# Attention inside a four-layer kernel: split fp32r products against plain fp32 matmuls

## What was changed

Scores, probabilities times values, and the output projection each become one matmul on fp32 operands in place of `product` with its three matmuls on halves. The operands (qT, kT, V, PT, OT, wo) exist once, as fp32; ScalarE's copies write them and VectorE's subtractions for their low halves are gone, with their semaphores. V is copied straight from the projection's PSUM bank, so that rows of keys alone are kept beside it. The projections to q, k and v keep `product`, as do the other layers.

```diff
-        qT = pair("qT", [P, 2, REP, S])
-        kT = pair("kT", [P, 2, KEYS])
-        V = pair("V", [P, 4, 2, 2, HD])
+        qT = sb("qT", [P, 2, REP, S], F32)
+        kT = sb("kT", [P, 2, KEYS], F32)
+        V = sb("V", [P, 4, 2, 2, HD], F32)
...
-                at_least(act, s["v_lo"], n - 1)
+                at_least(act, s["pv_done"], (g - 3) * 2)
+                kv_of = two[1][:].rearrange("p (c m n) -> p c m n", c=2, m=2)
+                act.activation(V[:, b % 4, :, j, :], kv_of[:, :, 1, :], ACT.Copy).then_inc(s["v_copied"], 1)
                 act.activation(qs[:, j], two[0][:], ACT.Copy).then_inc(s["q_copied"], 1)
-                act.activation(ks[:, j], two[1][:], ACT.Copy).then_inc(s["copied"], 1)
...
-                product(pe, out[:, 0:keys], both(qT, ALL, b % 2, h, slice(j * P, j * P + P)),
-                        both(kT, ALL, b % 2, slice(0, keys)), True, False, shared=True)
+                pe.matmul(out[:, 0:keys], qT[:, b % 2, h, j * P:j * P + P], kT[:, b % 2, 0:keys],
+                          start=True, stop=False, skip_group_check=True)
...
-                at_least(pe, s["pT_hi"], u - 1)
-                at_least(pe, s["pT_lo"], u - 1)
+                at_least(pe, s["pT_ready"], u - 1)
...
-                    ins = product(pe, out[:, :, at], both(V, ALL, b % 4, kt // 2, kt % 2),
-                                  both(PT, ALL, half, kt, ALL, at), kt == 0, kt == 3, shared=True)
+                    ins = pe.matmul(out[:, :, at], V[:, b % 4, kt // 2, kt % 2], PT[:, half, kt, :, at],
+                                    start=kt == 0, stop=kt == 3, skip_group_check=True)
...
-                    ins = product(pe, banks[7][:, j * D:j * D + D], both(OT, ALL, h, slice(j * P, j * P + P)),
-                                  both(wo, ALL, slice(h * D, h * D + D)), j == 0 and h == 0, h == REP - 1,
-                                  shared=True)
+                    ins = pe.matmul(banks[7][:, j * D:j * D + D], OT[:, h, j * P:j * P + P],
+                                    wo[:, h * D:h * D + D], start=j == 0 and h == 0, stop=h == REP - 1,
+                                    skip_group_check=True)
...
-            def pT_lo(g, n):
-                u, j, kt = g * UNITS + n, n % 2, keys_of(n % 2) // P
-                v.wait_ge(s["pT_hi"], u + 1)
-                at = (ALL, n // 4, slice(0, kt), n // 2 % 2, slice(j * P, j * P + P))
-                v.tensor_tensor(PT[1][at], banks[2 + j][:, 0:kt * P].rearrange("p (k n) -> p k n", k=kt),
-                                f32(PT[0][at]), ALU.subtract).then_inc(s["pT_lo"], 1)
...
-                if n and lies(g):
-                    pT_lo(g, n - 1)
```

More of the change, by code:

```diff
@@ L867, in attention @@
         raw, raw_o, w = weights.raw, weights.raw_o, weights.w
-        wo = pair("c_wo", [P, WO])
+        wo = sb("c_wo", [P, WO], F32)
         cos, sin, headnorm = weights.cos, weights.sin, weights.headnorm
@@ L875, in attention @@
         qs = sb("q_rows", [P, 2, NQ], F32)
-        ks = sb("kv_rows", [P, 2, 4 * HD], F32)
+        ks = sb("k_rows", [P, 2, 2 * HD], F32)
         sq = sb("squares", [P, NQ + 2 * HD], F32)
@@ L891, in attention @@
         probs = sb("probs", [P, 2, KEYS], F32)
-        PT = pair("PT", [P, 2, 4, 2, S])
-        OT = pair("OT", [P, REP, S])
+        PT = sb("PT", [P, 2, 4, 2, S], F32)
+        OT = sb("OT", [P, REP, S], F32)
         def heads(eng, step, own=None, per=0):
@@ L904, in heads @@
                 step(GROUPS + n // UNITS, n // UNITS, n % UNITS, KV)
-        names = """wo_hi wo_lo constants power_set projected q_copied copied squared sums_done
+        names = """wo_copied constants power_set projected q_copied copied squared sums_done
             means_done r_ready roped rope_added qk_ready
-            qk_turned qkT_hi qkT_lo v_hi v_lo scores_ready negmax_done bias_ready exp_done rtotal_done
-            probs_ready p_turned pT_hi pT_lo pv_done oT_hi oT_lo out_half_done out_done out_added"""
+            qk_turned qkT_copied v_copied scores_ready negmax_done bias_ready exp_done rtotal_done
+            probs_ready p_turned pT_ready pv_done oT_copied out_half_done out_done out_added"""
         s = {n: sem("c_" + n) for n in names.split()}
@@ L929, in rope @@
             for src, at, table, m in ((qs[:, j], slice(0, NQ), 0, REP),
-                                      (ks[:, j, 2 * HD:3 * HD], slice(NQ, NQ + HD), 1, 1)):
+                                      (ks[:, j, HD:2 * HD], slice(NQ, NQ + HD), 1, 1)):
                 a, o1, o2 = heads(src), heads(t1[:, at]), heads(t2[:, at])
@@ L944, in _ @@
                 sp.dma_start(raw[:], one(dram["wqkv"])).then_inc(s["w_loaded"], 16)
-                sp.wait_ge(s["wo_lo"], kv)
+                sp.wait_ge(s["wo_copied"], kv)
                 sp.dma_start(raw_o[:], one(dram["wo"])).then_inc(s["wo_loaded"], 16)
@@ L963, in squares @@
                 p.tensor_tensor(sq[:, 0:NQ], qs[:, j], qs[:, j], ALU.mult).then_inc(s["squared"], 1)
-                kk = ks[:, j].rearrange("p (c n) -> p c n", c=2)[:, :, 0:HD]
-                p.tensor_tensor(sq[:, NQ:].rearrange("p (c n) -> p c n", c=2), kk, kk,
-                                ALU.mult).then_inc(s["squared"], 1)
+                p.tensor_tensor(sq[:, NQ:], ks[:, j], ks[:, j], ALU.mult).then_inc(s["squared"], 1)
             def inverse_root(g, b, j):
@@ L999, in split_hi, with copy_wo, copy @@
                 act.activation(w[0][:, at], raw[:, at], ACT.Copy).then_inc(s["w_hi"], 1)
-            def split_wo_hi(kv):
+            def copy_wo(kv):
                 act.wait_ge(s["wo_loaded"], kv * 16 + 16)
                 at_least(act, s["out_done"], kv * B)
-                act.activation(wo[0][:], raw_o[:], ACT.Copy).then_inc(s["wo_hi"], 1)
-            def copy(g, j, two=banks[4:6]):
+                act.activation(wo[:], raw_o[:], ACT.Copy).then_inc(s["wo_copied"], 1)
+            def copy(g, b, j, two=banks[4:6]):
                 n = g * 2 + j
@@ L1016, in v_hi @@
[L1016 to L1022, removed]
+                act.activation(ks[:, j].rearrange("p (c n) -> p c n", c=2), kv_of[:, :, 0, :],
+                               ACT.Copy).then_inc(s["copied"], 1)
@@ L1023, in qkT_hi, with qkT_copy @@
+            def qkT_copy(g, b, j):
                 act.wait_ge(s["qk_turned"], g * 2 + j + 1)
                 at_least(act, s["scores_ready"], (g - 1) * UNITS)
-                act.activation(qT[0][:, b % 2, :, j * P:j * P + P],
-                               banks[4][:].rearrange("p (h n) -> p h n", h=REP), ACT.Copy).then_inc(s["qkT_hi"], 1)
-                act.activation(kT[0][:, b % 2, :].rearrange("p (c n) -> p c n", c=2)[:, :, j * P:j * P + P],
+                act.activation(qT[:, b % 2, :, j * P:j * P + P],
+                               banks[4][:].rearrange("p (h n) -> p h n", h=REP), ACT.Copy).then_inc(s["qkT_copied"], 1)
+                act.activation(kT[:, b % 2, :].rearrange("p (c n) -> p c n", c=2)[:, :, j * P:j * P + P],
@@ L1028, in qkT_hi, with oT_copy @@
                                banks[5][:, 0:2 * P].rearrange("p (c n) -> p c n", c=2),
-                               ACT.Copy).then_inc(s["qkT_hi"], 1)
-            def oT_hi(g, half):
+                               ACT.Copy).then_inc(s["qkT_copied"], 1)
+            def oT_copy(g, half):
                 act.wait_ge(s["pv_done"], g * 2 + half + 1)
                 at_least(act, s["out_done"] if half else s["out_half_done"], g)
-                act.activation(OT[0][:, 2 * half:2 * half + 2, :], banks[6][:].rearrange("p (h n) -> p h n", h=2),
-                               ACT.Copy).then_inc(s["oT_hi"], 1)
+                act.activation(OT[:, 2 * half:2 * half + 2, :], banks[6][:].rearrange("p (h n) -> p h n", h=2),
+                               ACT.Copy).then_inc(s["oT_copied"], 1)
@@ L1052, in divide, with pT_copy @@
                                scale=rtotal[:, slot:slot + 1]).then_inc(s["probs_ready"], 1)
-            def pT_hi(g, n):
+            def pT_copy(g, n):
                 u, j, kt = g * UNITS + n, n % 2, keys_of(n % 2) // P
@@ L1057, in pT_hi @@
                 at_least(act, s["pv_done"], g * 2 + n // 4 - 1)
-                act.activation(PT[0][:, n // 4, 0:kt, n // 2 % 2, j * P:j * P + P],
+                act.activation(PT[:, n // 4, 0:kt, n // 2 % 2, j * P:j * P + P],
                                banks[2 + j][:, 0:kt * P].rearrange("p (k n) -> p k n", k=kt),
-                               ACT.Copy).then_inc(s["pT_hi"], 1)
-            copy(0, 0)
+                               ACT.Copy).then_inc(s["pT_ready"], 1)
+            copy(0, 0, 0)
             norm.scalar_hi(act, 1)
[L1064 to L1070, removed]
+            copy(0, 0, 1, first_banks[0, 1])
+            copy(1, 1, 0, first_banks[1, 0])
+            qkT_copy(0, 0, 0)
+            qkT_copy(0, 0, 1)
+            copy(1, 1, 1, first_banks[1, 1])
             exp(0, 0, 0)
@@ L1079, in step @@
                     if lies(g - 1):
```

(68 more changed lines are left out.)

## The program it belongs to

```python
q, k = rms_norm(q, q_norm_w), rms_norm(k, k_norm_w)
...
k_full = jnp.concatenate([k_ctx, k], axis=1)
...
scores = jnp.einsum('blhd,bmhd->bhlm', q, k_full) * scale + mask
probs = jax.nn.softmax(scores, axis=-1)
out = jnp.einsum('bhlm,bmhd->blhd', probs, v_full)
out = out.reshape(B, L, NUM_HEADS * HEAD_DIM)
return out @ wo
```

## Baseline

| | before |
|---|---|
| median of 3 runs | 926.83 us (924.64 to 933.23) |
| profiled execution, its span | 933.9 us, 931.8 us |
| PE / PEld busy | 827.5 us (89%) / 710.9 us (76%) |
| DVE / ACT / POOL busy | 748.7 us (80%) / 534.5 us (57%) / 352.4 us (38%) |
| DVE, low half of the probabilities (L1336, 128 times) | 78.9 us |
| mean granted TensorE clock | 0.948 |

### One profiled run, no edit

How to read it: one execution, slowest core, us unless ns; L and a number is a source line. 1 busy time by engine, 2 the same in 40 slices (tenths; PEclk the granted TensorE clock), 3 DMA queues, 4 the chain that set the end, 5 groups by cost and what they waited for, 6 DMA issues and landing times. The chain is left out here.

```text
span 931.8 us, 16551 instructions
## 1 busy us (share of the span) xinstructions
PE 827.5 (89%) x5183; PEld 710.9 (76%) x5183; DVE 748.7 (80%) x1584; ACT 534.5 (57%) x1079; POOL 352.4 (38%) x404
## 2 busy tenths in 40 slices
PE   4898999999668989998898999999985899999995
PEld 3776788888556867877776777777763699999995
DVE  5775888888888998898987988889877578888882
ACT  2113332222246877777676877767773177777772
POOL 2100222223344555455445455445300334444422
PEclk9898999999779999999999999999999599999998
DMA  6001011110100010000100100000006378798832
GB/s 215 1 1 34 18 51 51 51 51 1 45 1 1 24 46 1 1 18 8 46 1 2 40 0 0 1 1 1 1 2 224 119 223 229 184 265 223 226 75 23
DMA packets 24251, 58.36 MB, mean 63 GB/s; under 512 B 5160, under 2 KB 11696, under 8 KB 23664
## 3 DMA queue, kind: packets, MB, share of 16 engines
q1 hardware_dynamic: 18128, 48.56, 15.7%
q0 software_dynamic: 5760, 7.87, 5.5%
q10 hardware_dynamic: 288, 1.05, 0.4%
HBM read 51.43 MB, written 6.03 MB: 62 GB/s over the span
## 5 line engine op out<-in xcount | busy, mean ns | idle before, releaser
L1058 ACT ACTIVATE PT_hi<-bank 128x384 fp32r<-128x384 f32 (+1 forms) x128 | 70.2, 548 | 83.1 <-PE bank L1167 83.0
L1051 ACT ACTIVATE probs<-probs,exp_rtotal 128x384 f32<-128x384 f32 (+1 forms) x128 | 85.6, 669 | 27.7 <-DVE exp_rtotal L1343 25.8
L1325 DVE TENSOR_REDUCE negmax<-bank 128x1 f32<-128x384 f32 (+1 forms) x128 | 78.8, 615 | 26.5 <-PE bank L1158 23.2
L1044 ACT ACTIVATE probs<-bank,exp_bias,r 128x384 f32<-128x384 f32 (+1 forms) x128 | 92.1, 720 | 4.1 <-issue 2.3
L1336 DVE TENSOR_TENSOR PT_lo<-bank,PT_hi 128x384 fp32r<-128x384 f32 (+1 forms) x128 | 78.9, 616 | 16.3 <-ACT PT_hi L1058 13.7
L1609 POOL DMA_INDIRECT out_x<-d_y_rows,d_scatter_index x30 | 50.8, 1693 | 92.4 <-DVE d_y_rows L1824 87.9
L972 POOL TENSOR_TENSOR r<-means,c_minus_half 128x6 f32<-128x6 f32 x32 | 46.0, 1438 | 101.9 <-DVE means L1287 101.9
L1167 PE MATMUL bank<-ident,probs 128*128 128x128 f32 x448 | 72.6, 279 | 12.4 <-ACT probs L1051 12.1
L1805 DVE TENSOR_TENSOR d_w_lo<-d_w_raw,d_w_hi 128x1024 fp32r<-128x1024 f32 x60 | 73.4, 1226 | 7.4 <-ACT d_w_hi L1638 6.8
L963 POOL TENSOR_TENSOR squares<-q_rows 128x512 f32<-128x512 f32 x32 | 34.3, 1073 | 99.9 <-ACT kv_rows L1014 98.9
L88 PE MATMUL bank<-d_hT_of_slot_hi,d_w_lo 128*128 128x256 f32 x240 | 69.7, 290 | 2.7 <-DVE d_hT_of_slot_lo L1815 2.7
(11 more groups left out here) (270 smaller groups left out, 2883.2 us busy)
## 6 DMA issues: line engine op xcount, KB each, us to landing
d_w_raw<-in_wd SPq DMA_DIRECT2D x60, 512.0 KB, 4.7
b_w_raw<-in_wb SPq DMA_DIRECT2D x17, 384.0 KB, 3.0
c_w_raw<-in_wqkv SPq DMA_DIRECT2D x4, 1024.0 KB, 5.0
c_wo_raw<-in_wo SPq DMA_DIRECT2D x4, 512.0 KB, 3.9
ctxT_raw<-in_ctxT ACTq DMA_DIRECT2D x2, 512.0 KB, 6.9
x<-in_x SPq DMA_DIRECT2D x2, 512.0 KB, 7.0
h_rows<-h SPq DMA_DIRECT2D x2, 512.0 KB, 5.2
out_x<-x SPq DMA_DIRECT2D x1, 1024.0 KB, 7.9
```

Of the source, the lines that this page charges most:

```text
L1044: act.activation(probs[:, slot, 0:keys], banks[slot][:, 0:keys], ACT.Exp, bias=bias[:, slot:slot + 1], scale=r[:, b % 4, n % 2, n // 2:n / ...
L1051: act.activation(probs[:, slot, 0:keys], probs[:, slot, 0:keys], ACT.Copy, scale=rtotal[:, slot:slot + 1]).then_inc(s["probs_ready"], 1)
L1058: act.activation(PT[0][:, n // 4, 0:kt, n // 2 % 2, j * P:j * P + P], banks[2 + j][:, 0:kt * P].rearrange("p (k n) -> p k n", k=kt), ACT.C ...
L1325: v.tensor_reduce(negmax[:, slot:slot + 1], banks[slot][:, 0:keys], AX_X, ALU.max, negate=True).then_inc(s["negmax_done"], 1)
```

## On the chip

Change in run time: +1.9%.

The changed kernel takes 947.59 us (median of 4 runs, 946.56 to 948.97) against 929.54 us before (median of 4, the three of above and one beside the changed kernel's runs): 1.019 of the time, 95% interval 1.0158 to 1.0225, or 18 us more.

What follows compares the result with a forecast made beforehand. The prediction took TensorE to bound attention: 927 us, plus 55 for dearer plain fp32 matmuls, less 20 of TensorE's idle time, gave 962 us, between 943 and 983.

Steps and rivals of the forecast that it cites:

- The main cause: In attention, TensorE sets the pace, so what counts is one plain fp32 matmul's cost against the three it replaces.
- The price: Attention's scores, values and output projection: plain matmuls cost TensorE 3.4 us more a group, about 55 us over 16 groups.
- the way to the other side: Attention's plain matmuls cost half the assumed price: TensorE loses 4.6 us a group, about 870 us; faster by over 1%: 0.07.
- The idle time: Of TensorE's some 40 us idle over attention, about half, 20 us, goes through longer matmuls and VectorE's relief.

## Review

### Why the prediction was right in its direction and twice too large

The forecast was 962 us (943 to 983), 35 us slower; measured were 947.6 us, 18 us slower. The time lies in the range, near its lower end: the path and the sign were right, and the terms of the sum were off.

**The main cause was forecast and holds.** TensorE sets the pace of attention (after the change it is busy for 402.8 of the 427.5 us behind the opening, in which the first group is prepared), and a plain fp32 matmul keeps it longer than the three fp32r matmuls it replaces: 0.86 us against 0.69 at 512 columns, 0.43 against 0.36 at 256, by the distance of starts. With the matmuls made plain, and VectorE still computing every low half, the kernel took 953.56 us against 932.75, 20.8 us more. With four fp32r matmuls on one copy of the operands in place of three it took 963.21 us, 40 us more than with three (923.04): more columns through TensorE, more time. The Trainium skill, "FP8 and Floating Point Precision", section "TensorE Precision Notes", says that true fp32 takes four passes through the array. The trace agrees: four times 512 columns, by estimate at one column a cycle of 2.4 GHz, are 0.853 us, and 0.86 was measured.

**The price was put too high: 55 us, where the rows give 46.** It was scaled from a plain matmul of the top-2 layer that ran at half clock, 0.89 us for 256 columns, as if half the time at full clock were 0.445; measured were 0.43. For each of the 16 groups: scores 4 x (0.86 + 0.65), values 2 x (3 x 0.86 + 0.43), output projection 8 x 0.43, together 15.5 us, against 12.6 before; 2.9 x 16 = 46. That the older matmul had only 8 rows to sum did not matter: its price carried over to 128 rows, so the way to the other side (a plain matmul at half that price) was not taken. The time forecast for that way, 870 us, was not its own sum either: 4.6 us less in each of 16 groups are 74 us, which leads to 853.

**The idle time: its size was near, its reason mostly wrong.** The forecast let half of some 40 us of TensorE's idle time go, because VectorE is relieved and because longer matmuls hide the waits. From 300 to 680 us idle fell by 12 us, from 33.5 to 21.4, and over the whole of attention by 15, from 50.9 to 35.7. Little of that is relief. The forecast took it that TensorE's next steps wait for the low half of the probabilities; in the trace of the kernel before no wait of TensorE ends with it, and all its waits for low halves are 3.0 us, against 15.6 for q and k after their rotation. With the low halves taken away and three fp32r matmuls kept, idle was 30.3 us and the wait for q and k still 17.0; with plain matmuls and VectorE's work kept, idle was 24.1. In time, the relief was worth about 8 us with three fp32r matmuls (0.9911 of the time before) and about 3 us, within the uncertainty, with plain ones (1.0227 against 1.0191). With plain matmuls TensorE is still working while the other engines go through their chains.

**The clock was missing from the sum.** Before, TensorE's granted clock fell to half six times between 300 and 680 us, each time after a gap in its work, and stayed there some 3.4 us; 3.4 us at half clock is some 1.7 us of work lost, 10 us in all, and the opening of attention adds 2 (at a mean clock of 0.82 for 49 us before, 0.85 for 46 us after). With plain matmuls the clock stayed at 1.00 between 300 and 680 us; that this is because the same gaps became shorter (the waits for q and k are 12.1 us in all, the longest 1.0, against 15.6 and 1.4) is likely and was not tested by itself. That the falls hang on the gaps is shown: with three fp32r matmuls on one copy there were five; with 26 us of useless matmuls put into the gaps in which TensorE waits for q and k there were none. The times point the same way, each at the edge of the noise: 917.3 us against 923.04 with three fp32r matmuls, while the same useless matmuls made the plain kernel some 5 us slower. The kernel before shows it too: its 14 executions beside the experiments ran from 927.04 us, at a mean granted clock of 0.957, to 933.74 us, at 0.946. The Trainium skill, "TensorE: Matmul & The Clock Gate", section "A second HAM failure mode: psum-queue depth-cycling", describes a kernel in which small idle times between groups of matmuls come so often that the clock falls and rises again and again. The trace agrees: no single wait for q and k was over 1.4 us in the run with five falls.

**The sum as it came out,** over the whole of attention in the profiled pair: 46 us of price, less 15 of idle time and 12 of clock, is 19 us, against 12.8 by which attention grew. The remaining 6 us are not assigned by any run. Against the forecast's 55 less 20, the price is 9 us lower, the idle time gives 5 less, and the clock gives 12 more; the errors of price and clock point the same way, and the range held because it reached 19 us below the forecast.

### What to carry to other kernels

To replace three fp32r matmuls on halves by one plain fp32 matmul, compare the distance of starts (here 3 x 0.23 against 0.86 us at 512 columns): it pays only where the engine that makes the halves holds TensorE up, and an engine that is 87% busy in that stretch, as VectorE was here, need not do that: look for its results among TensorE's waits (3.0 us of 380 here). Before a longer or shorter TensorE stage is priced, read the granted clock of its stretches: where gaps let it fall, denser work gives a part of its price back, and leaner work can lose a part of its gain (here, four fp32r matmuls in place of three cost 40 us where the distance of starts gives 67).

### What was not expected of the hardware

Adding matmuls did not make a kernel slower, and by its medians made it faster: 26 us of work that nothing uses, in 28 gaps, took the time from 0.991 to 0.985 of the kernel before (the intervals overlap), and the clock no longer fell between 300 and 680 us. And a plain fp32 matmul shows in the trace as two matmuls with a weight load each, 0.43 us apart at 512 columns; four fp32r matmuls at 0.23 us would take 0.92 us, and the kernel with four was some 13 us slower than the plain one (1.0332 against 1.0191 of the time before).
